# First attention's query, key and gate projections as two-by-two block products with seven products

**Profiler page.** The page is one execution under the profiler, slowest core; times in us unless marked ns, Lnnn a source line. Parts: engine busy times, 40 slices in busy tenths (PEclk is TensorE's granted clock), DMA queues, the critical chain, the costliest instruction groups (busy, mean ns, idle before and its releaser), DMA issues. The chain is left out here.

```text
span 2007.0 us, 26438 instructions
## 1 busy us (share of the span) xinstructions
PE 1912.0 (95%) x10439; PEld 1503.6 (75%) x10439; DVE 854.6 (43%) x1583; ACT 438.2 (22%) x534; POOL 614.2 (31%) x695
## 2 busy tenths in 40 slices
PE   6999999999999999999999869998989999988999
PEld 5888888888888888888888758886764444456887
DVE  5242342433432433423424443322567788725611
ACT  3111111111111111111111120101313566643200
POOL 4312231221311313222300225534740212234432
PEclk9999999999999999999999979999996999988999
DMA  4010100110110010101000112210133233001111
GB/s 159 30 58 30 58 30 29 58 58 0 58 58 29 29 58 29 58 29 57 29 8 16 48 41 79 79 48 1 70 58 59 50 53 55 15 32 38 52 48 68
DMA packets 36523, 93.17 MB, mean 46 GB/s; under 512 B 7200, under 2 KB 11936, under 8 KB 31968
## 3 DMA queue, kind: packets, MB, share of 16 engines
q1 hardware_dynamic: 35808, 90.86, 15.4%
q10 hardware_dynamic: 640, 1.31, 0.4%
HBM read 75.89 MB, written 2.10 MB: 39 GB/s over the span
## 5 line engine op out<-in xcount | busy, mean ns | idle before, releaser
L160 PE MATMUL a_ps<-xh_h,a_w_h 128*128 128x512 f32 x768 | 307.1, 400 | 3.9 <-POOL a_w_l L311 2.5
L162 PE MATMUL a_ps<-xh_h,a_w_l 128*128 128x512 f32 x768 | 301.4, 392 | 0.0
L161 PE MATMUL a_ps<-xh_l,a_w_h 128*128 128x512 f32 x768 | 300.5, 391 | 0.0
L71 POOL TENSOR_TENSOR tick<-neg_half 128x1 f32<-128x1 f32 x48 | 24.8, 516 | 615.5 <-PE a_ps L162 615.5
L438 DVE TENSOR_TENSOR x<-x,a_ps 128x1024 f32<-128x1024 f32 x64 | 78.2, 1222 | 260.5 <-PE a_ps L162 260.5
L1218 ACT ACTIVATE a_pr<-a_ps 128x1024 f32<-128x1024 f32 (+1 forms) x192 | 153.3, 812 | 89.9 <-PE a_ps L1425 72.0
L160 PEld LDWEIGHTS a_ps<-xh_h,a_w_h 128*128 128x128 f32 x768 | 144.8, 189 | 32.1 <-DVE xh_l L113 4.5
L162 PEld LDWEIGHTS a_ps<-xh_h,a_w_l 128*128 128x128 f32 x768 | 144.4, 188 | 30.3
L161 PEld LDWEIGHTS a_ps<-xh_l,a_w_h 128*128 128x128 f32 x768 | 144.8, 189 | 28.0
L160 PE MATMUL a_ps<-a_w_h,xh_h 128*128 128x512 f32 x352 | 143.2, 407 | 12.5 <-POOL a_w_l L292 6.6
L1445 PE MATMUL a_ps<-a_K,a_Q 64*128 64x512 f32 (+2 forms) x384 | 136.0, 446 | 11.9 <-DVE a_mx L1324 9.2
(11 more groups left out here) (187 smaller groups left out, 3657.9 us busy)
## 6 DMA issues: line engine op xcount, KB each, us to landing
a_raw<-in_a_wqkgv SPq DMA_DIRECT2D x30, 1024.0 KB
f_raw<-in_f_w SPq DMA_DIRECT2D x33, 320.0 KB, 2.9
a_raw<-in_a_wout SPq DMA_DIRECT2D x32, 256.0 KB
f_raw<-in_f_w SPq DMA_DIRECT2D x32, 256.0 KB, 2.6
a_cst<-in_a_cst SPq DMA_DIRECT2D x32, 129.0 KB, 2.0
a_Q<-a_q_h SPq DMA_DIRECT2D x64, 64.0 KB
a_K<-a_k_h SPq DMA_DIRECT2D x54, 64.0 KB
a_raw<-in_a_wqkv SPq DMA_DIRECT2D x3, 1024.0 KB, 4.8
```

The source lines that it names most:

```text
L71: nc.gpsimd.tensor_tensor(top["tick"][:, :], top["neg_half"][:, 0:1], top["neg_half"][:, 1:2], ALU.mult)
L160: nc.tensor.matmul(out, w_hi, x_hi, start=start, stop=False)
L161: nc.tensor.matmul(out, w_hi, x_lo, start=False, stop=False)
L162: return nc.tensor.matmul(out, w_lo, x_hi, start=False, stop=stop)
```

**Starting point.**

| | us |
|---|---|
| profiled execution, time | 2008.76 |
| its span | 2007.0 |
| TensorE matmul busy | 1912.0 (95%) |
| VectorE busy | 854.6 (43%) |
| ScalarE busy | 438.2 (22%) |
| GpSimd busy | 614.2 (31%) |

**Reference program.**

```python
x = x + _L0_attn_ref(_layernorm(x), qkv_w, out_w, gate_w, norm_w)

def _L0_attn_ref(hidden_states, qkv_w, out_w, gate_w, norm_w):
    qkv = jax.nn.silu(hidden_states @ qkv_w.T).reshape(b, s, h, 3, d)
    q, k, v = ...
    # per block of tokens
    intra = (q @ k.T * diag_decay) @ v
    inter = (q * q_decay) @ kv
    kv = kv * block_decay + (k * k_decay).T @ v
    ...
    xf = attn * rsqrt(mean(attn * attn) + EPS)
    return sigmoid(hidden_states @ gate_w.T) * (norm_w * xf) @ out_w.T
```

**Change tried.** Two projections that share their input (query and key of a head, or the gates of two heads) are stacked to a matrix of two block rows; the channels and the tokens are cut in halves as well. Of this two-by-two block product seven products of two channel slices are made, with four sums of weight blocks (GpSimd), four sums of input blocks (made once, on VectorE) and seven sums of products (VectorE, from PSUM, with one copy by ScalarE). Values and two of the 32 gates (the first and the last) stay plain. The values of the first group are now made at the start, between the layer norm's transposes. The split weights of a pair lie in one buffer of two parts, no longer in one for each of four heads, and they are loaded in two halves.

```diff
-    for j: project(Q_UNIT[j], j, 0); update; project(K_UNIT[j], j, 512); attend; project(G_UNIT[j], j, 1024)
...
+            def product(name):
+                out, at = ps[:, BANKS[name], :], FACTOR[name]
+                for k in range(2):
+                    w = slice(at + k * P, at + (k + 1) * P)
+                    last = mm3(nc, out, w_h[:, w], w_l[:, w], *TIMES[name][k], k == 0, k == 1)
+                last.then_inc(s(name), 1)
+
+            def first_products(p, free, prepared):
+                pe.wait_ge(s("wx_ready"), prepared)
+                pe.wait_ge(*free[0])
+                product("p1")
+                product("p5")
+                for wait in free[1:]:
+                    pe.wait_ge(*wait)
+                product("p6")
+                product("p7")
+
+            def last_products(p, prepared):
+                pe.wait_ge(s("wy_ready"), prepared)
+                pe.wait_ge(s("e1"), p + 1)
+                product("p2")
+                pe.wait_ge(s("u2"), p + 1)
+                product("p3")
+                pe.wait_ge(s("u3"), p + 1)
+                product("p4")
...
+                # TensorE, one step (head n = 4 * g + j)
+                first_products(p, free, ready)
+                if not start:
+                    update(n, jp)
+                last_products(p, ready)
+                if not start:
+                    attend(n, jp)
+                if j == 0 and not first:
...
+                    output_pair(2 * g - 1, [(s("v_ready"), 4 * g - 1), (s("v_ready"), 4 * g)])
+                if j == 1 or (j == 2 and not last):
+                    pg = g_pair(g, j)
+                    first_products(pg, after_pair(pg), pg + 1)
+                    last_products(pg, pg + 1)
...
+                if j == 3:
+                    output_pair(2 * g, after_pair(p + 1))
+                score(n, start)
...
+            # VectorE
+            def sums(p, n, u1, to22, sq_free):
+                dve.wait_ge(s("e1"), p + 1)
+                dve.wait_ge(s("p6"), p + 1)
...
+                nc.vector.tensor_tensor(U2, C12, u1, ALU.add).then_inc(s("u2"), 1)
...
+                dve.wait_ge(s("p7"), p + 1)
+                nc.vector.tensor_tensor(U3, C21, U2, ALU.add).then_inc(s("u3"), 1)
...
+                dve.wait_ge(s("p5"), p + 1)
...
+                nc.vector.tensor_tensor(to22, P5, U3, ALU.add).then_inc(s("c22"), 1)
+                nc.vector.tensor_tensor(U2, P5, U2, ALU.add).then_inc(s("u2_p5"), 1)
+
+            def last_sums(p, n, u1, to11, to12, to21):
+                dve.wait_ge(s("p2"), p + 1)
+                nc.vector.tensor_tensor(to11, C11, u1, ALU.add).then_inc(s("c11"), 1)
+                dve.wait_ge(s("p3"), p + 1)
...
+                nc.vector.tensor_tensor(to12, C12, U2, ALU.add).then_inc(s("c12"), 1)
+                dve.wait_ge(s("p4"), p + 1)
+                nc.vector.tensor_tensor(to21, C21, U3, ALU.add).then_inc(s("c21"), 1)
...
+                # VectorE, one step
+                sums(p, n, U1_QK, kT[:, X2], n - 1)
+                if not start:
+                    states(n, jp)
+                last_sums(p, n, U1_QK, qT[:, X1], qT[:, X2], kT[:, X1])
+                if not start:
+                    gate(n, jp, 2 * g + (1, 1, 2, 2)[j])
+                if j == 1 or (j == 2 and not last):
...
+                    sums(pg, n, U1_G, two[:, X2], n)
+                if not start and j < 3:
+                    gate_parts(n, jp, 2 * g)
+                if j == 1 or (j == 2 and not last):
+                    dve.wait_ge(s("g_ready"), n)
+                    last_sums(pg, n, U1_G, one[:, X1], one[:, X2], two[:, X1])
...
+                decay(n, g, j)
+                if j == 3:
+                    add_out(2 * g)
+                    gate_parts(n, jp, 2 * g + 1)
+                if j == 0 and not first:
+                    add_out(2 * g - 1)
...
+            # GpSimd: weights of a pair
+            def split_pair(g, i, plain_ahead=False):
...
+                    pool.wait_ge(s("p7"), p)
...
+                both(w_h[:, 0:A12], w_l[:, 0:A12], raw[:, 0:A12], "wx_ready", "wx_hi", p)
...
+                    pool.wait_ge(s("p4"), p)
...
+                both(w_h[:, A12:WP], w_l[:, A12:WP], raw[:, A12:WP], "wy_ready", "wy_hi", p)
```

More of the change, by code:

```diff
@@ L247, in load_out @@
[L247 to L254, removed]
+                if i == 1:
+                    for k in range(KT):
+                        sp.dma_start(first_v[k], wv[0, k]).then_inc(s(f"first_v_in{k}"), 16)
@@ new lines, in step @@
+            def step(g, j, first, last):
+                if j == 0:
+                    if not first:
+                        for i in range(2):
+                            sp.wait_ge(s("o_ready"), 4 * g - 3 + i)
+                            load_o(g, i - 2)
+                    load_pair(g, 2)
+                    if not first:
+                        load_cst(g, 1)
+                    if not first and not last:
+                        for k in range(KT):
+                            if k < 2:
+                                sp.wait_ge(s("o_ready"), 4 * g - 1 + k)
+                            else:
+                                sp.wait_ge(s("wv_ready"), 4 * g + 1 + k)
+                            load_v(g + 1, k)
+                    for i in range(2):
+                        if first and i == 1:
+                            sp.wait_ge(s("wg0_split"), 1)
+                        elif last:
+                            sp.wait_ge(s("o_ready"), 4 * g - 1 + i)
+                        elif not first:
+                            sp.wait_ge(s("wv_ready"), 4 * g + 5 + i)
+                        load_o(g, i)
+                if j == 1:
+                    load_pair(g, 3)
+                    load_cst(g, 2)
+                    load_pair(g, 4)
+                if j == 2:
+                    load_cst(g, 3)
+                    load_pair(g, 5)
+                    if first:
+                        for k in range(2):
+                            sp.wait_ge(s("o_ready"), k + 1)
+                            load_v(1, k)
+                    if not last:
+                        load_pair(g, 6)
+                if j == 3 and not last:
+                    load_cst(g, 4)
+                    load_pair(g, 7)
+                    if first:
+                        for k in (2, 3):
+                            sp.wait_ge(s("wv_ready"), k + 1)
+                            load_v(1, k)
+                        sp.wait_ge(s("wv_ready"), 6)
@@ L314, in _, with both @@
[L314 to L327, removed]
+            def both(to_h, to_l, src, done, hi, n):
+                split_hi(nc.gpsimd, to_h, src).then_inc(s(hi), 1)
+                pool.wait_ge(s(hi), n + 1)
+                nc.gpsimd.tensor_tensor(to_l, src, to_h, ALU.subtract).then_inc(s(done), 1)
@@ new lines, in _, with step @@
+            for t in TO[5:]:
+                ln_gpsimd(nc, pool, s, b, TO, t)
+            add_weights(0, 0)
+            split_pair(0, 0)
+            add_weights(0, 1)
+            def step(g, j, first, last):
+                if j == 0:
+                    split_pair(g, 1)
+                    if not first:
+                        split_o(g, -2, 4 * g)
+                        split_o(g, -1, 4 * g)
+                    add_weights(g, 2)
+                    if not first:
+                        if not last:
+                            for k in range(KT):
+                                split_v(g + 1, k, 4 * g + (1, 2, 2, 3)[k])
+                        for i in range(2):
+                            split_o(g, i, 4 * g + (1 if last else 3))
+                if j == 1:
+                    split_pair(g, 2)
+                    add_weights(g, 3)
+                    split_pair(g, 3)
+                    add_weights(g, 4)
+                if j == 2:
+                    split_pair(g, 4)
+                    add_weights(g, 5)
+                    split_pair(g, 5, last)
+                    if first:
+                        pool.wait_ge(s("plain_done"), 1)
+                        split_o(0, 0, 1)
+                        split_o(0, 1, 1)
+                    if not last:
+                        add_weights(g, 6)
+                if j == 3 and not last:
+                    split_pair(g, 6)
+                    if first:
+                        for k in range(KT):
+                            split_v(1, k, (2, 3, 3, 4)[k])
+                    add_weights(g, 7)
@@ new lines, in gates @@
+            def gates(p, n, one, two):
+                act.wait_ge(s("p1"), p + 1)
+                act.wait_ge(s("attn_done"), n)
+                nc.scalar.copy(U1_G, C11).then_inc(s("e1"), 1)
+                act.wait_ge(s("c12"), p + 1)
+                nc.scalar.activation(one[:, :], one[:, :], ACT.Tanh, scale=0.5).then_inc(s("one_ready"), 1)
+                act.wait_ge(s("c21"), p + 1)
+                nc.scalar.activation(two[:, :], two[:, :], ACT.Tanh, scale=0.5).then_inc(s("th_ready"), 1)
```

(146 more changed lines are left out.)

442 lines of the change are left out of this document (255 added, 187 removed).

**Effect.** The edit saved 1.4% of the run time.

The kernel with the change takes 1975.86 us (median of 4 executions, 1973.96 to 1979.78), against 2000.4 us of the kernel before beside it; the ratio is 0.9859, 95% interval 0.9833 to 0.9885. A second set gives 1972.71 us against 2004.02 us, 0.9851 (0.9816 to 0.9886). The executions of the kernel before spread from 1998 to 2014 us and its profiled ones lie in the upper part, so the two spans, 2007.0 and 1972.8 us, differ by more than the medians.

What follows compares the result with a forecast made beforehand. TensorE was taken to bound the first attention: 2001 us less 64 us of removed matmuls plus 12 us of waiting gives 1949 us. Predicted 1950 us, between 1932 and 1984 us.

Steps and rivals of the forecast that it cites:

- the outcome to which the forecast gave 0.03: Whole kernel: the case that its time stays the same, chance 0.03, beside faster 0.90 and slower 0.07.
- the prediction's sum: Whole kernel: 2001 us less 64 us of removed matmuls plus 12 us of waiting gives 1949 us.
- The matmul term: First attention, TensorE: 282 matmuls of 0.227 us leave, 64 us, all on the path as nothing else fills the time.
- The added work on VectorE: First attention: seven sums of 681 ns a pair, about 224 us in all, VectorE from about 39% to about 60% busy.
- a slack near 1 us: First attention, each pair: sums hide behind products, the update or attend's 3.27 us, with about 1 us to spare.
- the chain of a pair: First attention: a pair's second half of products waits for VectorE's sums, the next pair's banks for the last sums.
- The output step: First attention, steps with their gate: decay and four 1222 ns accumulations precede the output products, about 1 us of waiting.
- The sum of the waits: First attention: waiting estimated at 1.5 us a group, 12 us in all.
- The loss at the start: Kernel start: VectorE time goes to differences of x, but value products fill it, about nothing lost.
- The rival: First attention: all 47 pairs wait 1.6 us for sums or weights, 75 us lost, about 2012 us; slower had 0.07.

**Why the prediction was right in its direction and too high in its gain.**

The forecast was 1950 us in a range of 1932 to 1984 us; 1976 us lies in it, and the kernel is faster as forecast. The gain was 24.5 us by the medians (31 us in a second set), not 50 us. At a ratio of 0.9859 it is clear of noise but under 2%; whoever calls changes under 2% the same has here the outcome to which the forecast gave 0.03.

Main cause: TensorE was the bound of the first attention and lost 282 matmuls of 0.227 us, 64 us, but 25 us of that came back as waits, so the first attention gained 39 us. About half of these waits come from VectorE's instructions on SBUF being held up by GpSimd's new work. Per group of four heads the first attention gained 140.6 - 135.0 = 5.6 us instead of 36 x 0.227 = 8.2 us. The other part of the miss, from 39 us to the 24.5 us of the medians, lies outside the prediction's sum and is only in part explained (below).

- The matmul term, 64 us "all of it on the path". The price of a matmul was right: with both waits of a group removed (below) a group took 132.2 us, 8.4 us less than before, so the changed order has room for the whole term. In the old order it hasn't: with 288 matmuls left out of the kernel before and nothing added, the time fell by 44 us, not 65 us, and a group by 6.8 us, not 8.2 us, because the output products then idled 1.45 us a group until the gate was made.
- The added work on VectorE. Seven sums of 681 ns a pair were priced rightly (680 to 693 ns after), and the share of about 60% too (146 of 230 us).
- The step that failed: "a slack near 1 us" for the chain of a pair. That count named the sums and the matmuls that hide them, at durations from a trace in which GpSimd never worked on weights beside the instructions that make the gated output; these two stand ahead of the sum that frees the next pair's bank, and their growth was not counted. With GpSimd at 135 instead of 66 us of 230, the high part of the gated output went from 747 to 1847 ns on average, its low part from 1284 to 1675 ns and the decay from 1222 to 1687 ns. In one step that is 2.54 + 1.88 instead of 0.75 + 1.28 us, 2.4 us more in front of that sum. The slack became an idle time of 0.62 us, about 0.8 us from one matmul to the next, behind each of 15 gate pairs: 12 us.
- What shows it: with most of GpSimd's low parts of the weights left out and VectorE's order untouched, the high part came back to 860 ns, these waits vanished and the kernel took 1955.72 us against 1972.71 us. With the sum of one of a group's two gate pairs moved ahead of the gate instructions, and GpSimd as it was, only its step got faster (27.6 to 26.8 us) and the other stayed; the kernel took 1961.03 us. So the wait needs both, the hold-up and the place in the queue.
- The output step. The forecast of about 1 us of waiting a group, where gate, decay and accumulation stand before the output products, was right: the third part of the output products starts 0.96 us late (0.80 us of it idle), and 1.05 us came back with the first two accumulations ahead of the decay.
- The sum of the waits. Forecast 12 us; 15 x 0.8 + 8 x 0.96 = 19.7 us in the steady part, and at the end of the attention two that the sum had not: 3.0 us for the weights of the last plain gate and 2.8 us for VectorE's last key product. 64 - 19.7 - 5.8 = 38.5 us, and the first attention ended 39.1 us earlier. The loss at the start was put at about nothing, and there was none: the first state update begins at 73.1 instead of 75.1 us.
- From 39 us to the medians. 34.2 us lie between the two profiled spans. Behind the first attention 839.8 us stood against 844.7 us; a second profile of the same kernel has 841.3 us, and the difference lies where one stretch of the second attention had a granted clock of 0.87 or 0.91. The rest is the kernel before, whose executions take 1998 to 2014 us. The mean granted clock (1 is 2.4 GHz throughout, 0.5 is 1.2 GHz throughout) goes with them: 17 of 40 took under 2002 us, at 0.974 to 0.977, and 14 over 2008 us, at 0.965 to 0.971, while the change's eight had 0.965 to 0.970. Among the executions at 0.970 or less the medians are 2010.3 us (13 of the kernel before) and 1974.3 us (8 of the change), 36 us apart, near the 39 us of the first attention. The 24.5 us set the change against four executions of 1999 to 2003 us, times that elsewhere went with the higher mean clock, which the change never had. Whether the clock is the cause, why it differs and in which stage stay open.
- The rival, a wait of 1.6 us for every pair until the sums or the weights are there, had the right thing waited for, the sums, at half the size and in only 15 of 47 pairs. That GpSimd's work makes VectorE's sums late was neither in the rival nor in the sum.

With the high part on ScalarE and the accumulations ahead of the decay the kernel took 1947.67 us, 0.9727 (0.9714 to 0.974) of the kernel before, and the steady waits were gone.

**What to carry to other kernels.**

When work is taken from the bound engine and given to two others, price it with durations taken where both of those work at once; in the change, VectorE's instructions that read only SBUF took up to 3.4 times as long beside GpSimd (2542 against 747 ns), those with an input in PSUM the same as alone. In an in-order queue put what the bound engine waits for ahead of what nobody waits for, and move an instruction that is held up to an engine that is not. Before counting a removed term whole, leave it out alone and look at which chain comes up under it. Where the times of one kernel spread with the granted clock, set executions of the same clock against each other.

**What the runs showed of the hardware.**

Instructions of VectorE between 100 and 1060 us of the change, split by whether any GpSimd instruction on two tensors of weights ran at the same time (means worked out from the trace, in ns, with their number):

| VectorE instruction | none beside it | one beside it |
|---|---|---|
| high part, SBUF to SBUF | 747 (6) | 2134 (23) |
| low part, two inputs in SBUF | 1285 (6) | 1781 (22) |
| accumulation, one input in PSUM | 1220 (15) | 1216 (41) |
| key product, from PSUM | 1278 (6) | 1273 (22) |

The profile counts the hold-up as busy time of the instruction held up, not as a wait: the view of waits names VectorE as the one that TensorE waited for, and only the growth of a duration points to GpSimd. That the high part, with a single SBUF input, is among the held-up ones could not be read from the kernel before, where GpSimd never worked on weights beside it; the Trainium skill ("SBUF — State Buffer", section "Who interferes with whom") counts this form among those that can take both ports, and the 747 and 2134 ns agree.
